# A six-block decoder on eight cores: linear-attention denominators on a path of their own, three layer norms left as centred rows, and the first loads from one array

## What was changed

Five parts. (1) The ones column of the linear attention's V goes. The running sum of k is a product of its own (`kc`: k times the triangle, and for the second tile also k of the first tile times ones); VectorE multiplies it by q, sums per head and inverts (`den`), ScalarE spreads the 16 inverses over 256 columns (`dw`), TensorE turns them (`rb`), ScalarE copies them, and VectorE multiplies `lout` by them (`ob`) directly into the operand of the output product. The steps `to` and `tp` and ScalarE's copy of `lout` are gone; heads are packed in pairs with 48 columns. (2) After outx, ffn and outy the rows are only centred (256 r minus the row's sum, which the adding instruction accumulates), and TensorE may turn them at once. Their variance and rstd are computed beside that and go in later as scales: into the quantiser's scale, the rotary constants, V, the tanh's scale, the gating and the residuals. (3) Where rows are still normalised, eps comes through extra entries of the statistics instead of an addition on GpSimd. (4) The semaphore increments that nothing waits for (`passed`) go. (5) Transposed x, QKV chunks, rotary and mask constants lie in one DRAM array, part after part in load order, each part one contiguous block. The four order texts and their banks are new. A cut version:

```diff
+EARLY = ("xt", 0, 1, "rope", 2, 3, "mask") + tuple(range(4, 12))
...
-qkv0.r0@0 qkv0.r1@7 qkv0.r2@3 qkv0.r3@2 f.a1@0756 qkv0.r4@1 qkv0.r5@3 qkv0.r6@7 f.a2@1025 qkv0.v2@6 p.a2@01 qkv0.v3@3 qkv0.v1@6 p.a3@20 qkv0.r7@7
...
+qkv0.r0@4 qkv0.r1@3 qkv0.r2@1 qkv0.r3@5 f.a1@6043 qkv0.r4@7 qkv0.r5@6 qkv0.r6@2 f.a2@5470 qkv0.v2@6 qkv0.r7@4 qkv0.v1@5 p.a2@70 qkv0.v3@2 p.a3@36
...
+CENTRED = ("outx", "ffn", "outy")
+NORM = {"nx": "out0", "ny": "out1", "mz": "md"}
+NORMED_BY = {"tx": "nx", "tq": "outx", "t1": "ffn", "ty": "ny", "mx": "outy"}
...
-        def passed(eng):
-            eng.sem_inc(waits_passed, 1)
...
+            def early(sem_in, dst, part, count=1):
+                block = early_d[part:part + count].rearrange("c p n -> p c n")
+                load(sem_in, (dst, block))
+            early(xt_in, xT[:, :, :].rearrange("p k n -> p (k n)")[:, None, :], EARLY.index("xt"))
             for n in range(8):
-                load(w0_in[n], (wqkv0[:, n, :, :], wqkv0_d[:, n]))
+                early(w0_in[n], wqkv0[:, n:n + 1, :, :].rearrange("p c k n -> p c (k n)"), EARLY.index(n))
                 if n == 1:
-                    load(rope_in, (rope_mask[:, 2 * P:2 * P + 2 * N], rope_mask_d[:, 2 * P:2 * P + 2 * N]))
+                    early(rope_in, rope_mask[:, None, 2 * P:2 * P + 2 * N], EARLY.index("rope"))
                 if n == 3:
-                    load(mask_in, (rope_mask[:, 0:2 * P], rope_mask_d[:, 0:2 * P]))
-                    load(ident_in, (ident[:, :], ident_d))
+                    block = early_d[EARLY.index("mask")]
+                    load(mask_in, (rope_mask[:, 0:2 * P], block[:, 0:2 * P]))
+                    load(ident_in, (ident[:, :], block[:, 2 * P:3 * P]))
             for n in range(8, 12, 2):
-                load(w0_in[n], (wqkv0[:, n:n + 2, :, :], wqkv0_d[:, n:n + 2]))
+                early(w0_in[n], wqkv0[:, n:n + 2, :, :].rearrange("p c k n -> p c (k n)"), EARLY.index(n), 2)
...
-                        link(nc.gpsimd.tensor_scalar(var_e[:, t:t + 1], mv[:, t, 1:2], EPS, None, ALU.add), 0)
-                        nc.gpsimd.tensor_tensor(rstd[:, t:t + 1], var_e[:, t:t + 1], half_neg[:, 0:1], ALU.pow).then_inc(ln_rstd, 1)
+                        var = var_e[:, t:t + 1] if kind in CENTRED else mv[:, t, 1:2]
+                        rs = rstd[:, t:t + 1]
+                        nc.gpsimd.tensor_tensor(rs, var, half_neg[:, 0:1], ALU.pow).then_inc(ln_rstd, 1)
+                        if kind in CENTRED:
+                            pool.wait_ge(ln_rstd, rstd_of(stage))
+                        if kind == "outx":
+                            nc.gpsimd.tensor_scalar(least_scale[:, t:t + 1], var, rs, 1e-5, ALU.mult, ALU.mult).then_inc(least_scale_ready, 1)
+                        if kind == "ffn":
+                            if t == 0:
+                                pool.wait_ge(late_in, 16)
+                            nc.gpsimd.tensor_scalar(rope1[:, t, :, :], rope1[:, t, :, :], rs, 1.0, ALU.mult, ALU.mult).then_inc(rope1_scaled, 1)
+                        if kind == "outy":
+                            nc.gpsimd.tensor_scalar(half_rstd[:, t:t + 1], rs, 0.5, 1.0, ALU.mult, ALU.mult)
+                            nc.gpsimd.tensor_scalar(half_rstd2[:, t:t + 1], rs, rs, 0.5, ALU.mult, ALU.mult).then_inc(moe_scales, 1)
...
-                        copy_out(kind, part, V1[:, int(part), :, 0:D1], D, "p (a d) -> p a d", a=H)
+                        t = int(part)
+                        act.wait_ge(ln_rstd, rstd_of(f"ffn.{t}"))
+                        b, done = filled(act, kind, part)
+                        nc.scalar.activation(V1[:, t, :, :].rearrange("p m (s d) -> p m s d", s=3)[:, :, 0::2, :],
+                                             b[:, 0:D].rearrange("p (m s d) -> p m s d", m=HP, s=2), ACT.Copy, scale=rstd[:, t:t + 1]).then_inc(done, 1)
                     if kind == "vy":
                         copy_out(kind, part, Vy[:, :, :, 0:D1], 512, "p (t a d) -> p t a d", t=TT, a=H)
                     if kind == "tlk":
                         turned(kind, part, kT[:, :, tok(int(part))])
-                    if kind == "lout":
-                        copy_out(kind, part, oTr[int(part)], 512, "p (m n) -> p m n", m=4)
-                    if kind == "tp":
-                        turned(kind, part, oTT[int(part)])
+                    if kind == "dw":
+                        t = int(part)
+                        act.wait_ge(den_ready, t + 1)
+                        nc.scalar.activation(den_wide[t].rearrange("p (h d) -> p h d", h=H), rden1[:, t, 2, :, None].broadcast_to([P, H, D1]),
+                                             ACT.Copy).then_inc(den_widened, 1)
+                    if kind == "rb":
+                        turned(kind, part, den_inv[int(part)])
...
+                        act.wait_ge(moe_scales, tile + 1)
+                        nc.scalar.activation(sg[:, k % 2, 0:FCS[k % 2]], b[:, 0:FCS[k % 2]], ACT.Tanh, scale=half_rstd[:, tile:tile + 1]).then_inc(moe_tanh, 1)
...
-                    def link(ins, i, alone=False):
+                    def link(ins, i):
                         ins.then_inc(dve_seq, 1)
                         dve.wait_ge(dve_seq, DVE_LINK[(stage, i)] + 1)
-                        if alone:
-                            passed(dve)
                     def statistics(i, t):
-                        link(nc.vector.bn_stats(stats[:, t, :], r[:, t, :]), i, alone=True)
+                        dve.wait_ge(no_counts, 2 * (TT + 1))
+                        link(nc.vector.bn_stats(stats[:, t, 0:6], r[:, t, :]), i)
                         nc.vector.bn_aggr(mv[:, t, :], stats[:, t, :]).then_inc(ln_stats, 1)
+                    def centred(t):
+                        nc.vector.tensor_scalar(x[:, t, :], r[:, t, :], float(D), total[:, t:t + 1], ALU.mult, ALU.subtract).then_inc(x_ready, 1)
+                        dve.wait_ge(x_ready, normed(stage))
+                        nc.vector.tensor_tensor_reduce(r[:, t, :], x[:, t, :], x[:, t, :], 1.0 / D, D * D * EPS, ALU.mult, ALU.add,
+                                                       var_e[:, t:t + 1]).then_inc(ln_stats, 1)
                     def two(b):
                         return b[:, :].rearrange("p (t n) -> p t n", t=2)
-                    def normalised(dst, t, guard):
+                    def normalised(dst):
                         b, done = filled(dve, kind, part)
                         o = b[:, :].rearrange("p (h d) -> p h d", h=H)
-                        link(nc.vector.tensor_scalar(rden[:, 0, :], o[:, :, D1], guard, None, ALU.max), 0)
-                        link(nc.vector.reciprocal(rden[:, 1, :], rden[:, 0, :]), 1)
+                        link(nc.vector.reciprocal(rden[:, :], o[:, :, D1]), 0)
                         nc.vector.tensor_tensor(dst.rearrange("p (h d) -> p h d", h=H), o[:, :, 0:D1],
-                                                rden[:, 1, :, None].broadcast_to([P, H, D1]), ALU.mult).then_inc(done, 1)
+                                                rden[:, :, None].broadcast_to([P, H, D1]), ALU.mult).then_inc(done, 1)
...
+                    elif kind in ("out1", "md"):
+                        t = int(part)
+                        dve.wait_ge(ln_rstd, rstd_of(f"ffn.{t}" if kind == "out1" else f"outy.{t}"))
+                        b, done = filled(dve, kind, part)
+                        nc.vector.scalar_tensor_tensor(out=r[:, t, :], in0=x[:, t, :], scalar=rstd[:, t:t + 1], in1=b[:, 0:D],
+                                                       op0=ALU.mult, op1=ALU.add).then_inc(done, 1)
+                        emptied(dve, kind, part)
+                        statistics(0, t)
+                    elif kind == "outx":
+                        t = int(part)
+                        b, done = filled(dve, kind, part)
+                        dve.wait_ge(xb_ready, t + 1)
+                        added = nc.vector.tensor_tensor_reduce(r[:, t, :], b[:, 0:D], xb[:, t, :], 1.0, 0.0, ALU.add, ALU.add, total[:, t:t + 1])
+                        added.then_inc(done, 1)
+                        emptied(dve, kind, part)
+                        centred(t)
...
+                        dve.wait_ge(least_scale_ready, t + 1)
+                        link(nc.vector.tensor_scalar(scale, big, least_scale[:, t:t + 1], 1.0 / 7.0, ALU.max, ALU.mult), 1)
...
-                        link(nc.vector.tensor_tensor(r[:, t, :], r[:, t, :], x[:, t, :], ALU.add), 0)
-                        statistics(1, t)
+                        link(nc.vector.scalar_tensor_tensor(out=r[:, t, :], in0=x[:, t, :], scalar=rstd[:, t:t + 1], in1=r[:, t, :],
+                                                            op0=ALU.mult, op1=ALU.add, accum_out=total[:, t:t + 1]), 0)
+                        centred(t)
                     if kind == "qkv1":
                         t = int(part)
-                        if t == 0:
-                            dve.wait_ge(late_in, 16)
```

(93 more changed lines are left out.)

124 lines of the change are left out of this document (62 added, 62 removed).

## The computation

```python
def _layernorm(x, axis=-1, eps=1e-05):
    m = jnp.mean(x, axis=axis, keepdims=True)
    v = jnp.var(x, axis=axis, keepdims=True)
    return (x - m) / jnp.sqrt(v + eps)

x = _layernorm(x + _L0_attn_ref(...))    # out0: 16 heads of 64, windows of 128, rotary
x = _layernorm(x + _L0_xattn_ref(...))   # outx: cross attention
x = _layernorm(x + _L0_ffn_ref(...))     # ffn:  Hadamard, 4-bit activations, ternary weights
x = _layernorm(x + _L1_attn_ref(...))    # out1: causal linear attention, 16 heads of 16
x = _layernorm(x + _L1_xattn_ref(...))   # outy: cross attention with masks
x = _layernorm(x + _L1_ffn_ref(...))     # md:   8 experts, 32 tokens each, silu(x w1) * (x w3), then w2

# the linear attention: rotary on q and k, q = elu(q) + 1, k = elu(k) + 1, and for every token
kv = kv + jnp.einsum('bhd,bhm->bhdm', kt, vt)
ks = ks + kt
denom = jnp.maximum(jnp.einsum('bhd,bhd->bh', qt, ks), 1e-06)
out_t = jnp.einsum('bhd,bhdm->bhm', qt, kv) / denom[..., None]
```

## Baseline

| | |
|---|---|
| Time before | 204.46 us, median of 2 runs (194.61 and 214.31) |
| The profiled execution | 193.7 us |
| Span of its slowest core | 191.8 us (8 cores: 188.9 to 191.8) |
| Busy: TensorE matmul / VectorE / ScalarE / GpSimd | 172.6 (90%) / 116.3 (61%) / 93.1 (49%) / 55.9 us (29%) |
| Chain that ended last | PE 73%, DVE 10%, ACT 5%, DMA 4%, issue 3%, POOL 1% |
| Loaded from HBM | 30.59 MB, 161 GB/s over the span |

### Profiler output for the unedited kernel

How to read it: one execution, slowest core, us unless ns; L and a number is a source line. 1 busy time by engine, 2 the same in 40 slices (tenths; PEclk the granted TensorE clock), 3 DMA queues, 4 the chain that set the end, 5 groups by cost and what they waited for, 6 DMA issues and landing times.

```text
span 191.8 us, 4310 instructions; the slowest of 8 cores (188.9 to 191.8 us)
## 1 busy us (share of the span) xinstructions
PE 172.6 (90%) x1568; PEld 128.9 (67%) x1568; DVE 116.3 (61%) x372; ACT 93.1 (49%) x274; POOL 55.9 (29%) x83
## 2 busy tenths in 40 slices
PE   7979999999999999999998887889789879997990
PEld 7768788778868786798887645466556624663460
DVE  0087879796612559476675668986676467246233
ACT  2225668685710148897934023041399427960210
POOL 5063664695501306192761110102000020001101
PEclk9999999999999999999999999999999996999998
DMA  5999999999400393007800089700509992009401
GB/s 127 224 310 358 284 352 325 315 352 316 176 1 0 81 267 122 0 3 206 257 7 0 0 207 291 269 1 0 160 14 238 269 311 100 3 2 302 181 3 55
DMA packets 8613, 31.13 MB, mean 162 GB/s; under 512 B 912, under 2 KB 2320, under 8 KB 7952
## 3 DMA queue, kind: packets, MB, share of 16 engines
q1 hardware_dynamic: 8592, 30.85, 52.9%
HBM read 30.59 MB, written 0.26 MB: 161 GB/s over the span
## 4 chain that ended last, share of the span: by engine, by line
PE 73%; DVE 10%; ACT 5%; DMA 4%; issue 3%; POOL 1%; SPq 1%; POOLq 0%; DVEq 0%; ACTq 0%
PE bank L1093 35%; PE bank L1232 9%; PE bank L1376 5%; DMA w_area<-in_wqkv 4%; PE bank L1190 4%; ACT p_area L736 3%; PE bank L1261 3%; PE bank L1210 3%; PE bank L1255 3%; PE bank L1100 3%; PE bank L1201 2%; PE bank L1411 2%; PE bank L1247 2%; DVE lin_area L1042 1%; PE bank L1312 1%
## 5 line engine op out<-in xcount | busy, mean ns | idle before, releaser
L627 POOL TENSOR_SCALAR p_area<-p_area,rowinv 128x128 f32<-128x128 f32 (+1 forms) x32 | 25.1, 798 | 22.9 <-DVE rowinv L936 22.9
L656 POOL TENSOR_SCALAR var_e<-mv 128x1 f32<-128x1 f32 x12 | 2.8, 234 | 91.3 <-DVE mv L846 81.9
L747 ACT ACTIVATE pt_area<-bank 128x512 f32<-128x512 f32 (+1 forms) x48 | 23.8, 568 | 6.3 <-PE bank L1232 6.2
L1093 PE MATMUL bank<-xT,w_area 128*128 128x256 f32 (+1 forms) x128 | 23.1, 332 | 1.1 <-DMA w_area<-in_wqkv 1.1
L1232 PE MATMUL bank<-ident_s,p_area 128*128 128x128 f32 x176 | 23.0, 278 | 0.3 <-ACT p_area L736 0.3
L1093 PEld LDWEIGHTS bank<-xT,w_area 128*128 128x128 f32 x128 | 19.5, 193 | 4.8 <-DMA w_area<-in_wqkv 1.9
L1232 PEld LDWEIGHTS bank<-ident_s,p_area 128*128 128x128 f32 x176 | 19.4, 141 | 4.3 <-issue 1.8
L672 ACT ACTIVATE xT<-bank 128x256 f32<-128x256 f32 x10 | 3.8, 383 | 30.9 <-PE bank L1100 30.7
L732 ACT ACTIVATE p_area<-p_area,negmax 128x128 f32<-128x128 f32 (+1 forms) x32 | 14.1, 448 | 7.2 <-DVE negmax L924 7.2
L734 ACT ACTIVATE p_area<-bank,negmax 128x256 f32<-128x256 f32 x32 | 14.7, 482 | 4.6 <-DVE negmax L909 4.6
L736 ACT ACTIVATE p_area<-p_area,negmax 128x256 f32<-128x256 f32 x32 | 13.5, 501 | 6.5 <-DVE negmax L924 6.5
(11 more groups left out here) (164 smaller groups left out, 339.5 us busy)
## 6 DMA issues: line engine op xcount, KB each, us to landing
w_area<-in_w SPq DMA_DIRECT2D x9, 704.0 KB, 8.3
w_area<-in_w SPq DMA_DIRECT2D x6, 768.0 KB, 10.4
lin_area<-in_w SPq DMA_DIRECT2D x5, 704.0 KB, 10.9
w_area<-in_wqkv SPq DMA_DIRECT2D x8, 256.0 KB, 7.7
qk_area<-in_w SPq DMA_DIRECT2D x2, 704.0 KB, 13.0
w_area<-in_wqkv SPq DMA_DIRECT2D x2, 512.0 KB, 10.2
w_area<-in_wk SPq DMA_DIRECT2D x1, 1024.0 KB, 13.8
w_area<-in_wv SPq DMA_DIRECT2D x1, 1024.0 KB, 15.9
```

The costliest lines, as they stand in the source:

```text
L627: last = nc.gpsimd.tensor_scalar(p_ring[:, p, i, 0, 0:keys], p_ring[:, p, i, 0, 0:keys], rowinv[:, c, i, 0:1], None, ALU.mult)
L747: nc.scalar.activation(pt[:, slot, i, 0:cols], b[:, 0:cols], ACT.Copy).then_inc(done, 1)
L1093: last = mm(out, lhsT, rhs, start=(i == 0), stop=(i == len(pairs) - 1))
```

## A guess before measuring

TensorE was taken to bound the kernel (172.6 us busy of 191.8). Terms 1.0 + 1.5 + 1.0 - 0.8 + 2.0 + 0.8 + 0.2 = 5.7 us off 194.61 us gave 189 us, range 184 to 198 us.

## Timing with the edit

Run time went up by 8.4%.

The changed kernel takes 209.71 us (median of 13 executions, 208.68 to 210.42); the kernel before, beside it, 194.8 us (10 executions, 191.99 to 214.55). The medians lie 7.7% apart. One thing is needed to understand these numbers: a pair of neighbouring cores can lose part of TensorE's clock for most of an execution, and the slowest core sets the time, so one such pair makes the whole execution long, which the kernel before shows in some executions (four of these ten took more than 213 us) and the changed kernel in every one. With the long executions of the kernel before left out, the ratio is 1.0837, 95% interval [1.0752, 1.0922]: some 8% slower, not 3% faster. That ratio sets a lost clock against a kept one, so it says what the change does to the time of the chip, and nothing yet about the work itself.

The account below looks back on a forecast made before the run.

Parts of the forecast that it names:

- The start: First QKV chunks: TensorE's 1.14 us wait for a load shrinks because contiguous blocks land sooner; 1.0 us counted.
- The norms and the linear attention: Centred rows of four norms at 96 to 120 us 1.5, linear attention 1.0, outy.1 2.0, norms that stay 0.8 us.
- 0.8 for collisions: Linear attention stretch, 120 to 136 us: 0.8 us taken off for new work and collisions, VectorE busy 12.9 of 16.
- The sum: Whole kernel: all terms together save 5.7 us off 194.61 us, giving 189 us; faster by over 2%: 0.70.
- the remark on expert loads: Expert loads on the chain: they hold TensorE up nowhere now and should not with 2% less time.
- The strongest other way: Steps ahead of operands, eight VectorE passes of about 0.44 us in its busier stretches: 199 us; slower by over 2%: 0.07.

## Looking back

### Why the prediction was wrong

The main cause, outright: the change moves one small ScalarE step, the negation of the rotary sines, from ahead of the first copy to behind the second, and with it pairs of neighbouring cores lose 19% of TensorE's clock in every execution (in the profiled one six of eight cores, from 10 to about 171 us). That step moved back, and nothing else, gave executions of 188.6 us and left 1 pair of 20 low (1 of 5 executions), beside 9 of 20 (5 of 5 executions, 211.23 us) for the changed kernel on the same chip. That step alone, added to the kernel before with the new layout, made it 216.1 us with a low pair in 7 of 7 executions, beside 202.2 us for the kernel before on that chip; without the step it took 194.0 us on another chip, with a low pair in 1 of 10. (A low pair is two neighbouring cores at 0.875 or less on average.) Over all kernels with the sines late and TensorE's first steps in their order and pace, 37 of 39 executions had a low pair; with the sines first, 14 of 60. So the late sines make the rule of what also happens without them.

**The start: 1.0 us for loads that lie in order.** Right in size for the layout alone: it measured a ratio of 0.9944 [0.9897, 0.9991], which is 1.1 us. Not paid in the changed kernel: its first scores start at 14.26 us on core 0, before at 14.28. The prediction looked at the first 15 us for this one wait only. It read the new order of TensorE and not that of ScalarE, where the sines now stand third. Their negation ends at 9.8 us, GpSimd's first product waits for it, and TensorE, which before had no wait in front of its first scores on six of eight cores, now has one of 0.6 to 2.0 us. Among cores with a mean clock of 0.99 or more on one chip the median span was 185.5 us in the changed kernel and 184.0 us with the sines first, so by itself the late step costs about 1.5 us; the rest of the loss is the clock.

**The norms and the linear attention: 1.5 + 1.0 + 2.0 + 0.8 us, less 0.8 for collisions.** About right, though no run separates the terms. On a core that kept its clock TensorE idles 1.9 us instead of 3.6 from 96 to 120 us, and 1.7 instead of 2.4 from 120 to 136 us; at outy.1 the 1.97 us between the end of the sum and the last pass are now 0.05 us, and in the six microseconds around it TensorE idles 0.2 us where it idled 1.7, so some 1.5 of the 2.0 us counted there show.

**The sum: 5.7 us less, 189 us.** Near for the work, wrong for the kernel. On one chip, cores with a mean clock of 0.99 or more took 189.5 us in the kernel before (median), 185.5 us in the changed kernel, 4.0 us less, and 184.0 us in the changed kernel with the sines first, 5.5 us less. With the fifth chunk put ahead of the first scores and all else as changed, the executions without a low pair took 187.8 to 188.9 us beside 194.66 us, a ratio of 0.9671 [0.9622, 0.9721], 6.4 us less. Where both have a low pair the changed kernel is ahead as well: 208.7 to 211.7 us against 213.1 to 216.5 us. (The "2% less time" in the remark on expert loads is 3% by the prediction's own sum.)

**The step that failed** is one that the prediction never wrote down: that every term is paid at the granted clock that it read, 1.00 in all three stretches it used. The same instructions took 206.1 us on core 0 and 185.2 us on core 6 of one execution, the busy time of TensorE 193.6 against 170.7 us. The sign was in view: two times of one kernel, 194.61 and 214.31 us, 20 us apart, which the prediction used to widen its range by some microseconds and not to ask which of the two the change would make the rule. Had it taken the two as two levels, each less 5 us, the upper one would have been 209 us, near the measured time; nothing in the trace of before told, however, that the upper one would become the rule.

**The strongest other way, VectorE overloaded, 199 us**, did not occur: on a core that kept its clock VectorE is busy 15.2 of 16 us from 120 to 136 us, and TensorE idles less there than before.

What did not hold among the explanations afterwards: that a gapless start alone brings the clock down (the kernel before, its first products held back 6 to 8 us and then without a gap, had no low pair in 4 executions), that the contiguous loads do (old loads in the changed kernel: 209.6 us, new loads in the old kernel: 194.0 us), and that the early copy on ScalarE is needed for it (held back until the constants were in: 209.0 us, a low pair in 6 of 7 executions).

What stays open is how a late negation lowers the clock. The wait in front of the first scores is a candidate and no more. With a chunk put into it 2 of 5 executions and 2 of 20 pairs were low, where the late sines otherwise gave 37 of 39 executions; but on that chip the kernel before had no low pair in 9 executions, the variant with the first copy held had 8 of 28 pairs there, and the moved chunk left a new wait of 0.81 us behind the scores. Making TensorE wait for the first two copies, two gaps of 0.7 us, left no low pair in 6 executions, with a wait of 1.0 us still in front of the scores. And pairs that escape have much the same waits.

The profiles show two kinds of fall. In one the clock falls between 8 and 11 us, ahead of the scores and of the wait: so in both profiled executions of the changed kernel, and in one of the kernel before with the new layout alone, where the negation comes first and core 0 fell before its ScalarE and VectorE had begun on the chunks. In the other, pairs fall near 18 to 20 us, 2 to 4 us behind the scores: so in three profiled kernels, all with the sines late. In each of these three, other cores had shown a clock of 0.50 for some 3.5 us, from about 15 to 19 us, behind four chunks in one piece and a wait of 1.8 to 2.0 us; no other profile shows either at that time. Whether one brings the other no run shows. The numbers of executions are small.

### What to carry to other kernels

Before a sum of microseconds is believed, look at the granted clock of every core, and at the spread of the times of before: two levels 10% apart were here the sign that some executions lose the clock, and the change was decided by what it did to the first 20 us of dense work. A step of 0.4 us on an idle engine can be on the path there; read the new orders of all engines up to the first products, not only TensorE's. Where the clock falls, compare cores of one execution: a core that kept its clock shows what the change is worth, and here that pointed to executions of 188 us, which one moved step then gave in some of the executions, not in all. And when a wait is filled by moving work, look for the wait that the moved work leaves behind.

### What the runs showed of the hardware

- The granted clock fell to 0.81 for two neighbouring cores together, each pair by itself, and not by die: in one execution cores 0 to 5 had 0.85 on average and cores 6 and 7 0.99. Pairs fell between 8 and 11 us, near 18 to 20 us, near 93 us or between 156 and 170 us.
- Once fallen at the start, it stayed low for about 160 us (10 to 171 us; 20 to 178 us), on one pair each of two profiles longer (to 197 and 200 us), and in three profiles it fell again near 184 to 187 us; fallen near 93 us, it stayed low to the end.
- Another kind of fall goes to 0.50, core by core: near 15 us, for some 3.5 us, on seven cores in three profiles, each time behind four chunks in one piece and a TensorE wait of 1.8 to 2.0 us. Other cores with the same wait kept 1.00.
- The fall to 0.81 at the start cost 21 us of 206 on a core (206.1 against 185.2 us), since TensorE bounds this kernel; the other engines kept their speed (VectorE busy 119.0 us on core 0 and 117.6 us on core 6).
